# Three shared PSUM banks, 128-row q/k splits and x split from PSUM in an attention block

### Which function is being tuned?

```python
xt = x.reshape(B, C, N).transpose(0, 2, 1)                 # B 16, C 512, N 1024
qkv = (xt @ W_qkv + b_qkv).reshape(B, N, 8, 192)
q, k, v = jnp.split(qkv, 3, axis=-1)
attn = softmax(jnp.einsum('bihd,bjhd->bhij', q, k) * 64 ** -0.5)
res = jnp.einsum('bhij,bjhd->bihd', attn, v).reshape(B, N, 512)
x = (res @ W_out + b_out + xt).transpose(0, 2, 1).reshape(B, C, H, W)
y = relu6(jnp.einsum('rc,bc->br', w_guide, jnp.mean(x, axis=(2, 3))))
y = relu6((jnp.einsum('cr,br->bc', w_fuse, y) - bn_mean) * rsqrt(bn_var + eps) * bn_gamma + bn_beta)
out = x + y[:, :, None, None]
```

### Which lines change?

- The bank of the maxima and the two side banks become three banks that all side work takes in turn: `side_banks` goes through the order of the program and gives each item the bank that has been free longest; a q/k sum holds its bank from its first matmul to the end of its split.
- q and k of a half lie in 128 rows of one bank. ScalarE now writes the high part of both in one instruction and VectorE the low part of both in one; four transfers then bring the parts to where the products want them (k's high part to both halves of `k_twice`, k's low part to `k_low`, q's low part to the lower half of `q_both`).
- Of the eight chunks of x for the next image, four (before: five) are split beside the heads; ScalarE copies such a chunk into a side bank and VectorE subtracts from there. Four (before: three) are split by GpSimd between the images.
- `x_raw` goes; its place is taken by `gate_w`, which holds two chunks of x for part of the image and the gate's weights for the other part. The weights are kept in DRAM and loaded back for every image.
- All eight projections of the third pair of heads are made beside head 7 (before: four beside head 6, four beside head 7). The gate moves from head 2 to heads 1 and 2, the stores and loads of `acc` and the split of the result move by some units.

```diff
-QK_LOW = (2, 1)
+QK_LOW = (1, 1)
+SIDE_BANKS = 3
...
-OUT_AT = {(h, u): (*of, m, bank) for h, of in {3: (0, 0), 4: (0, 1), 5: (1, 0), 6: (1, 1)}.items()
-          for m, (u, bank) in enumerate(((7, 0), (8, 1), (9, 0), (10, 1)))}
-OUT_AT |= {(6, u): (2, 0, m, bank) for m, (u, bank) in enumerate(((11, 0), (13, 0), (14, 1), (15, 0)))}
-OUT_AT |= {(7, u): (2, 1, m, 1) for m, u in enumerate((1, 3, 5, 7))}
-TAIL_OUT_AT = {(h, u): (PAIRS - 1, h, m, bank) for h in range(2)
-               for m, (u, bank) in enumerate(((7, 0), (8, 1), (9, 0), (10, 1)))}
+OUT_AT = {(h, u): (*of, m) for h, of in {3: (0, 0), 4: (0, 1), 5: (1, 0), 6: (1, 1)}.items()
+          for m, u in enumerate((7, 8, 9, 10))}
+OUT_AT |= {(7, u): (2, m // 4, m % 4) for m, u in enumerate((0, 1, 2, 5, 6, 8, 9, 10))}
+TAIL_OUT_AT = {(h, u): (PAIRS - 1, h, m) for h in range(2) for m, u in enumerate((7, 8, 9, 10))}
...
-BOTTOM, JOIN, NORM, RES = (15, 19), (16, 20), (19, 29), (20, 30)
-
-
-X_LOAD_AT = {6: (6, 12), 7: (1, 6, 11)}
-X_AT = {6: (10, 15), 7: (4, 9, 14)}
-X_BESIDE = 5
-
-
-GATE_AT = {(2, 3): ("gate1",), (2, 8): ("gate2",)}
-ADD_GATE_AT, STORE_AT, ACC_AT = (9, 10, 11, 12), (10, 11, 12, 13), (1, 2, 3, 4)
-
+BOTTOM, JOIN, NORM, RES = (15, 19), (16, 20), (19, 29), (23, 32)
+
+
+X_LOAD_AT = {6: (7, 8, 13), 7: (0, 7)}
+X_AT = {6: (11, 14), 7: (3, 7)}
+X_BESIDE, X_EARLY = 4, 5
+
+
+GATE_AT = {(1, 13): ("gate1",), (2, 0): ("gate2",)}
+ADD_GATE_AT = {(2, 3): 0, (2, 6): 1, (2, 9): 2, (2, 12): 3}
+STORE_AT = {(2, 4): 0, (2, 7): 1, (2, 10): 2, (2, 13): 3}
+ACC_AT = {(2, 15): 0, (3, 0): 1, (3, 1): 2, (3, 2): 3}
+
+GATE_W_AT, GATE_KEPT_AT = (0, 3), (0, 15)
...
+SEAM_X = (("v", 0, 0), ("v", 1, 1), ("v", 2, 0), ("v", 2, 1))
...
+def side_banks(seam_order):
+
+
+
+    order, held, table, last_use, before = list(range(SIDE_BANKS)), set(), {}, {}, {}
+    for item in side_order():
+        if item is None:
+            order = [order[i] for i in seam_order]
+            continue
+        k = side_key(item)
+        bank = table.get(k, next(i for i in order if i not in held))
+        table[k] = bank
+        if item[0] == "set_up":
+            continue
+        before.setdefault(k, last_use.get(bank))
+        held.add(bank)
+        if item[0] != "qk" or whole(item):
+            held.discard(bank)
+            order.remove(bank)
+            order.append(bank)
+            last_use[bank] = k
+    return order, table, last_use, before
+
+
+_, SIDE_BANK, SIDE_LAST, SIDE_BEFORE = next(plan for plan in map(side_banks, permutations(range(SIDE_BANKS)))
+                               if plan[0] == list(range(SIDE_BANKS)))
...
-        ps_m = ctx.enter_context(nc.psum_tensor("ps_m", [P, HALF], F32))
-        ps_p = ctx.enter_context(nc.psum_tensor("ps_p", [P, 2, HALF], F32))
+        ps_p = ctx.enter_context(nc.psum_tensor("ps_p", [P, SIDE_BANKS, HALF], F32))
...
+        def x_raw(j):
+
+            return gate_w[:, j % 2, :] if j < X_EARLY else p_raw[:, j - X_EARLY, :]
+
+        def side_bank(item):
+
+            return ps_p[:, SIDE_BANK[side_key(item)], :]
+
+        def evacuated(b, item):
+
+            if item[0] == "qk":
+                return qk_lo_done, n_qk(b, 2 * item[1] + item[2])
+            if item[0] == "max":
+                return max_done, n_max(b, item[1] * MAX_UNITS + item[2])
+            if item[0] == "shift":
+                return top_row_done, n_shift(b, 2 * item[1] + item[2])
+            if item[0] == "den":
+                return den_done, n_head_half(b, 2 * item[1] + item[2])
+            if item[0] == "out":
+                return out_done, n_out(b, out_i(*item[1:]))
+            if item[0] == "x":
+                return x_lo_dve, n_x_dve(b + 1, item[1])
+            if item[0] == "gate1":
+                return y1_done, n_one(b, 0)
+            return y2_done, n_one(b, 0)
...
-            def twice(b, h, half):
-
-                sp.wait_ge(k_hi_done, n_qk(b, 2 * h + half))
+            def spread_high(b, h, half):
+
+                sp.wait_ge(qk_hi_done, n_qk(b, 2 * h + half))
                 cols = (h % 2, half_cols[half])
-                sp.dma_start(k_twice[(slice(0, DK), *cols)].bitcast(F32),
-                             k_twice[(slice(DK, P), *cols)].bitcast(F32)).then_inc(k_in[half], 16)
+                for to in (slice(0, DK), slice(DK, P)):
+                    sp.dma_start(k_twice[(to, *cols)].bitcast(F32),
+                                 q_both[(slice(DK, P), *cols)].bitcast(F32)).then_inc(k_in[half], 16)
+
+            def spread_low(b, h, half):
+
+                i = 2 * h + half
+                cols = (h % 2, half_cols[half])
+                sp.wait_ge(qk_lo_done, n_qk(b, i))
+                sp.dma_start(k_low[(slice(0, DK), *cols)].bitcast(F32),
+                             qk_low[DK:P, :].bitcast(F32)).then_inc(low_out, 16)
+                sp.wait_ge(k_in[half], n_k_dma(b, h))
+                sp.dma_start(q_both[(slice(DK, P), *cols)].bitcast(F32),
+                             qk_low[0:DK, :].bitcast(F32)).then_inc(low_out, 16)
...
-                            twice(b, item[1], item[2])
+                            spread_high(b, item[1], item[2])
+                            spread_low(b, item[1], item[2])
...
             def split_x(b, j):
+                act.wait_ge(x_loaded[j], b * 16)
+                nc.scalar.activation(x_hi[:, j % CK, half_cols[j // CK]], x_raw(j), ACT.Copy).then_inc(x_hi_done, 1)
                 if j < X_BESIDE:
-                    act.wait_ge(x_loaded, n_x_dma(b - 1, j))
+
+                    act.wait_ge(*evacuated(b - 1, SIDE_BEFORE["x", j]))
+                    nc.scalar.activation(side_bank(("x", j)), x_raw(j), ACT.Copy).then_inc(x_bank_done, 1)
...
-                nc.scalar.activation(k_twice[(slice(DK, P), *cols)], ps_p[DK:P, half, :], ACT.Identity,
-                                     bias=b_qk[DK:P, h:h + 1]).then_inc(k_hi_done, 1)
-                nc.scalar.activation(q_both[(slice(0, DK), *cols)], ps_p[0:DK, half, :], ACT.Identity,
-                                     bias=b_qk[0:DK, h:h + 1]).then_inc(qk_hi_done, 1)
+                nc.scalar.activation(q_both[(slice(None), *cols)], side_bank(("qk", h, half)), ACT.Identity,
+                                     bias=b_qk[:, h:h + 1]).then_inc(qk_hi_done, 1)
...
-                nc.vector.tensor_tensor(out=x_lo[cols], in0=x_raw[:, :], in1=x_hi[cols].bitcast(F32),
+                nc.vector.tensor_tensor(out=x_lo[cols], in0=side_bank(("x", j)), in1=x_hi[cols].bitcast(F32),
...
-            def q_low(b, h, half):
-
-                dve.wait_ge(qk_hi_done, n_qk(b, 2 * h + half))
-                cols = (h % 2, half_cols[half])
-                nc.vector.scalar_tensor_tensor(out=q_both[(slice(DK, P), *cols)], in0=ps_p[0:DK, half, :],
-                                               scalar=b_qk[0:DK, h:h + 1],
-                                               in1=q_both[(slice(0, DK), *cols)].bitcast(F32),
-                                               op0=ALU.add, op1=ALU.subtract)
-
-            def k_lower(b, h, half):
-                cols = (h % 2, half_cols[half])
-                nc.vector.scalar_tensor_tensor(out=k_low[(slice(0, DK), *cols)], in0=ps_p[DK:P, half, :],
-                                               scalar=b_qk[DK:P, h:h + 1],
-                                               in1=k_twice[(slice(DK, P), *cols)].bitcast(F32),
+            def qk_lower(b, h, half, prev=True):
+
+                i = 2 * h + half
+                dve.wait_ge(qk_hi_done, n_qk(b, i))
+                if prev or i:
+                    dve.wait_ge(low_out, (b * 2 * HEADS + i) * 32)
+                nc.vector.scalar_tensor_tensor(out=qk_low[:, :], in0=side_bank(("qk", h, half)), scalar=b_qk[:, h:h + 1],
+                                               in1=q_both[:, h % 2, half_cols[half]].bitcast(F32),
                                                op0=ALU.add, op1=ALU.subtract).then_inc(qk_lo_done, 1)
...
+                    for half, at in enumerate(QK_LOW):
+                        for item in beside(*divmod(g - at, UNITS)) if g >= at else []:
+                            if whole(item) and item[2] == half:
+                                qk_lower(b, item[1], half)
...
-                    pe.wait_ge(qk_lo_done, n_qk(b, 2 * h + half))
-                if i in (0, 4):
-                    pe.wait_ge(k_in[kh], n_head_dma(b, h))
-                if h or i:
-                    pe.wait_ge(max_done, n_max(b, h * MAX_UNITS + i - 1))
+                    pe.wait_ge(low_out, n_low_dma(b, 2 * h + half))
+                if i == 4:
+                    pe.wait_ge(k_in[1], n_k_dma(b, h))
+                free(("max", h, i))
                 first = (4 * half + block) * P
-                mm(ps_m[:, :], q_both[:, h % 2, first:first + P], k_twice[:, h % 2, half_cols[kh]],
+                mm(side_bank(("max", h, i)), q_both[:, h % 2, first:first + P], k_twice[:, h % 2, half_cols[kh]],
```

(89 more changed lines are left out.)

156 lines of the change are left out of this document (83 added, 73 removed).

### Where does the old version spend its time?

How to read it: one execution, slowest core, us unless ns; L and a number is a source line. 1 busy time by engine, 2 the same in 40 slices (tenths; PEclk the granted TensorE clock), 3 DMA queues, 4 the chain that set the end, 5 groups by cost and what they waited for, 6 DMA issues and landing times.

```text
span 4651.7 us, 78632 instructions
## 1 busy us (share of the span) xinstructions
PE 4265.5 (92%) x17448; PEld 3157.7 (68%) x17448; DVE 3803.1 (82%) x6368; ACT 3306.2 (71%) x6089; POOL 3174.1 (68%) x2489
## 2 busy tenths in 40 slices
PE   7999999999999999999999999999999999999997
PEld 5666666666766667666666666666666666666665
DVE  6878878788787887878878788787887878888786
ACT  5767767677676776767767677676776767767676
POOL 3867757677576775767757677676775767767676
PEclk9999999999999999999999999999999999999999
DMA  2111112121121211212112121111211112111121
GB/s 73 44 41 59 33 32 63 39 60 33 32 62 40 60 34 30 62 40 62 33 30 63 36 62 40 31 56 38 63 41 40 48 35 62 41 40 48 35 61 37
DMA packets 180045, 213.70 MB, mean 46 GB/s; under 512 B 95408, under 2 KB 96944, under 8 KB 179504
## 3 DMA queue, kind: packets, MB, share of 16 engines
q1 hardware_dynamic: 162224, 176.27, 14.1%
q10 hardware_dynamic: 17280, 31.46, 2.2%
HBM read 105.40 MB, written 34.08 MB: 30 GB/s over the span
## 4 chain that ended last, share of the span: by engine, by line
PE 49%; issue 19%; DVE 15%; ACT 9%; POOL 7%; ACTq 1%; DVEq 0%; DMA 0%; POOLq 0%; SPq 0%
PE ps_p L1015 10%; PE ps_m L1047 6%; PE ps_p L998 6%; PE ps_s L1075 6%; PE ps_s L1076 6%; PE ps_o L1089 5%; PE ps_o L1094 5%; DVE top_half L817 4%; DVE ps_t L872 4%; POOL p_lo L484 3%; PE ps_s L1033 3%; ACT p_raw L659 2%; DVE k_low L803 2%; POOL res L499 2%; DVE q_both L796 1%
## 5 line engine op out<-in xcount | busy, mean ns | idle before, releaser
L484 POOL TENSOR_TENSOR p_lo<-p_raw,p_hi 128x512 fp32r<-128x512 f32 x1792 | 2313.9, 1299 | 1104.0 <-ACT p_raw L659 1025.6
L817 DVE TENSOR_REDUCE top_half<-ps_m 128x1 f32<-128x512 f32 x2048 | 1404.5, 686 | 294.5 <-PE ps_m L1047 282.6
L645 ACT ACTIVATE p_hi<-ps_s 128x512 fp32r<-128x512 f32 x2048 | 1219.5, 595 | 589.0 <-PE ps_s L1076 543.8
L872 DVE TENSOR_TENSOR ps_t<-ps_t,p_raw 128x512 f32<-128x512 f32 x1536 | 1062.9, 692 | 135.8 <-ACT p_raw L659 126.0
L659 ACT ACTIVATE p_raw<-ps_s 128x512 f32<-128x512 f32 x1792 | 1065.7, 595 | 0.0
L1047 PE MATMUL ps_m<-k_twice,q_both 128*128 128x512 f32 x2048 | 877.6, 429 | 169.2 <-DVE top_half L817 139.1
L1075 PE MATMUL ps_s<-q_both,k_twice 128*128 128x512 f32 x2048 | 827.6, 404 | 55.9 <-issue 28.9
L1089 PE MATMUL ps_o<-p_hi,vv 128*128 128x512 f32 x2048 | 817.6, 399 | 0.0
L1094 PE MATMUL ps_o<-p_lo,vv 128*128 128x512 f32 x2048 | 814.3, 398 | 2.3 <-POOL p_lo L484 2.2
L1076 PE MATMUL ps_s<-q_shift,k_low 65*128 65x512 f32 x2048 | 815.1, 398 | 0.0
L1047 PEld LDWEIGHTS ps_m<-k_twice,q_both 128*128 128x128 f32 x2048 | 387.2, 189 | 503.0 <-DVE top_half L817 369.1
(11 more groups left out here) (105 smaller groups left out, 5664.5 us busy)
## 6 DMA issues: line engine op xcount, KB each, us to landing
acc<-in_x_dram SPq DMA_DIRECT2D x66, 512.0 KB, 5.8
k_twice<-k_twice SPq DMA_DIRECT2D x256, 128.0 KB, 2.2
q_shift<-q_both SPq DMA_DIRECT2D x256, 128.0 KB
side<-rcp_dram SPq DMA_DIRECT2D x256, 128.0 KB, 3.2
out_dram<-acc SPq DMA_DIRECT2D x64, 512.0 KB, 3.5
x_raw<-in_x_dram ACTq DMA_DIRECT2D x75, 256.0 KB, 2.9
p_raw<-in_x_dram ACTq DMA_DIRECT2D x45, 256.0 KB, 4.2
q_shift<-q_shift SPq DMA_DIRECT2D x256, 2.0 KB
```

What stands on the lines that cost most here:

```text
L484: nc.gpsimd.tensor_tensor(out=p_lo[:, g % LO_BUFS, :], in0=p_raw[:, g % RAW_BUFS, :], in1=p_hi[:, g % HI_BUFS, :].bitcast(F32), op=ALU.sub ...
L645: nc.scalar.activation(p_hi[:, g % HI_BUFS, :], ps_s[:, g % SCORE_BANKS, :], ACT.Exp, scale=SCALE).then_inc(p_hi_done, 1)
L817: nc.vector.tensor_reduce(out=top_half[:, 4 * half + block, kh:kh + 1], in_=ps_m[:, :], op=ALU.max, axis=AX_X).then_inc(max_done, 1)
L872: nc.vector.tensor_tensor(out=p_sum[:, :] if kt == KT - 1 else ps_t[:, :], in0=ps_t[:, :], in1=p_raw[:, g % RAW_BUFS, :], op=ALU.add).then ...
```

### What were the times without the change?

| What | Before |
|---|---|
| time, median of three runs | 4657.88 us |
| time of the profiled execution | 4653.48 us |
| its span | 4651.7 us |
| TensorE (PE) busy | 4265.5 us, 92% |
| VectorE (DVE) busy | 3803.1 us, 82% |
| ScalarE (ACT) busy | 3306.2 us, 71% |
| GpSimd (POOL) busy | 3174.1 us, 68% |
| instructions of PE, DVE, ACT, POOL | 17448, 6368, 6089, 2489 |
| share of the chain of waits: PE, issue, DVE, ACT, POOL | 49%, 19%, 15%, 9%, 7% |
| DMA traffic | 213.70 MB, 180045 packets |

### Did it help?

Faster: a run takes 4.0% less time than it did.

The changed kernel takes 4468.69 us, the median of four runs (4460.62 to 4479.87), beside 4657.22 us before: a ratio of 0.9595, with a 95% interval from 0.9573 to 0.9617.

A forecast was written before the change was run, and what follows sets the result against it. Where the change acts, TensorE was held up by the engines emptying its PSUM banks, with VectorE setting the pace in heads with maxima and projections. 4658 - 160 - 60 + 40 = 4478 us; predicted 4480 us, range 4370 to 4610.

The forecast's parts named there:

- 40 us of cost: SyncE's queue: four k/q copies per half for one, plus a 2.2 us landing wait before the reciprocal's trip, cost 40 us.
- VectorE sets the pace: Heads with maxima and projections: VectorE waits in order, so part of its and ScalarE's savings reaches the end, some 60 us.
- Three banks, 160 us: TensorE's side work: three banks in turn remove three quarters of 214.7 us of waits on max products and output projections.
- Projections to head 7: Head 6's projections go to head 7, where VectorE has few maxima; no time of its own given.
- The reciprocal behind SyncE's wait: First halves: late reciprocal holds GpSimd, its late p_lo stops TensorE, 246 us against 220 gained, about 4685 us; slower: 0.10.

### Why was the prediction right in its time and wrong in its sum?

It forecast 4480 us and 4468.7 were measured. But it reached this as 220 us of gain (160 from a third bank for the side work, 60 from less work on VectorE and ScalarE) less 40 us of cost (four copies of q and k in place of one, and SyncE's wait for a landing), and the runs show more of both.

**The main cause is the 128-row split, above all on ScalarE.** The change empties a q/k sum (the products that make q and k of half a head, in one PSUM bank) with one 128-row instruction on ScalarE and one on VectorE where two 64-row ones stood. With these put back to 64 rows and all else kept, the kernel took 4671.4 us, beside 4443.5 for the change and 4658.4 before on that chip: the whole gain is gone. With ScalarE's alone put back it took 0.9916 of the time before, against 0.9538: 172 us for 173 us of instructions. VectorE given 173 us of idle instructions right after it had released the bank cost 64 us. (The 0.9538 was measured on another chip than these two runs; by the 0.9595 of the first set of runs both differences would be some 27 us smaller.) VectorE's part was not put back alone; what both cost less what ScalarE's cost leaves it 56 us, or 83 by that ratio. The trace shows where: in the first half of a head, in which both sums are emptied, VectorE and ScalarE have 12.9 and 12.5 us of work in 13.3 us (14.8 and 13.6 in 16.2 before), and VectorE stands in its order until ScalarE is done. With both engines' parts put back, TensorE's max products wait 116.2 us for the bank that a q/k sum holds until its low part is written, 8.3 us in the change.

**"VectorE sets the pace", some 60 us from less work: this step failed.** The prediction held VectorE to be the one that limits, gave ScalarE's saving no time of its own and let 60 us of both reach the end; the split was worth 228 us, and ScalarE's part most of it. An instruction that stands ahead of the exponentials on ScalarE and ahead of VectorE's own part of the same sum cost about its whole duration here. How it does so was not taken apart: with ScalarE's part put back alone, TensorE waits 52.1 us for the low part of the exponentials (20.2 in the change) and 76.6 us for the parts of q and k (56.0), the bank waits for q and k rise from 8.3 to 31.8 us, and the granted clock of TensorE falls from 0.985 to 0.976, an estimated 44 us. The way of q and k is tight: issuing q's low part a few transfers later alone cost 75 us, and raised the max products' wait for it from 31.8 to 124.4 us.

**Three banks, 160 us: the mechanism right, the size dependent.** The products of the row maxima had one bank and waited 139.1 us until VectorE had reduced the one before; these waits are gone. Giving the maxima their own bank again cost 73 us; with the 64-row split back too it cost 156 us (129 by the other ratio). The 160 us were read from a profile in which VectorE was late, and the 128-row split makes it less late. The two terms were not independent and could not simply be added.

**Projections to head 7: named, but given no time.** With four of the third pair's eight projections put back beside head 6, the kernel took 107 us more (80 by the other ratio), where VectorE's adds account for 40 us. A part of that, 23.5 us, is a wait for the low part of the result, whose split the change had moved later as well, so the 107 us are not all the place's.

**40 us of cost: too small.** With banks and split both undone, the rest of the change leaves the kernel at 4828.9 us, 168 us above the one before; a part of this may be the closer order of VectorE's two instructions there. The largest piece found is one the prediction did not name: in head 3 the 2 MB of `acc` loads (the residual x of one image) now stand just ahead of the transfer of the transposed maxima on SyncE's queue. This is the queue in one image after the change (start us, us, engine, line, transfer):

```profile
2078.66 0.96 SPq L408 DMA_DIRECT2D acc<-in_x_dram  x2
2079.73 0.47 SPq L469 DMA_DIRECT2D q_shift<-q_both  x1
2080.39 0.96 SPq L408 DMA_DIRECT2D acc<-in_x_dram  x2
2081.78 0.66 SPq L475 DMA_DIRECT2D q_shift<-q_shift  x1
```

and this the longest pieces of the chain of waits after the change, around the same image (start us, us, what):

```profile
1948.78 4.71 DMA k_twice<-q_both
2081.78 6.97 DMA q_shift<-q_shift
2227.92 4.80 DMA q_both<-qk_low
2360.22 6.94 DMA q_shift<-q_shift
```

A transfer of 2 KB, issued at 2081.78, takes 7 us once per image, because it stands behind 2 MB; TensorE stops for up to 3.7 us. Of the 92.1 us of waits for the transposed maxima 50.4 are this; most of the rest, 33.5 us, lies between the images and in the first half of head 0, and its cause was not looked into. Before, the last of those loads had been issued 4.6 us ahead of the maxima's transfer (2173.35 and 2177.90 in its own trace), now 0.4 us ahead. With the loads cut to 16 columns, which leaves out most of the residual, the kernel took 0.9386 of the time before, 69 us less (95 by the other ratio), and the 50 us of waits were gone. "DMA: Bandwidth & Descriptors" of the Trainium skill says in "Queues, rings and completion order" that each DMA engine takes the descriptors of a ring in order; the trace agrees with that: the 2 KB landed 6.97 us after their issue, with 2 MB issued just ahead of them.

**The reciprocal behind SyncE's wait: seen, and small.** The prediction's strongest way to end slower was that SyncE's wait makes the reciprocal of the denominators late, GpSimd with it, and so TensorE by 246 us. GpSimd waited 69 times for the reciprocal in place of 16 (259.8 us beside 182.4), and TensorE 27.8 us for p_lo, the low part of the exponentials that GpSimd makes, in place of 2.2. Most of GpSimd's wait was absorbed, so the 246 us did not come. Waiting there was also the better of the two orders that were run: with q's low part issued later the kernel took 75 us more.

So the time came out right by luck: a gain and a cost, both taken too small, nearly cancelled. Left open is what makes up the rest of the 168 us; TensorE's waits of 30.5 and 23.3 us for the parts of q and k are two candidates from the trace, not tested.

### What carries over to other kernels?

Before a change with several parts is summed, ask which of its terms feed on the same lateness: here the shared banks were worth 73 us where the engine that empties them was relieved too, and 129 to 156 us where it was not. Look for stretches where two in-order engines are both nearly full and hand work to each other; an instruction taken off the first of the pair was worth about its whole duration here (145 to 172 us for 173), and a 64-row one took as long as a 128-row one (684 and 690 ns on ScalarE). When transfers are added to a queue, look at what bulk now lands just ahead of the small one that an engine waits for.

### What did the hardware show that I had not expected?

The stall of head 3 also lowers TensorE's clock behind it. The stretch in which the acc loads fill the DMA engines, and the two after it, of the changed kernel (windows, columns as above):

```profile
2084.00:2088.00 4.00, 1.17 (x5) 0.60 (x4) 1.84 (x4) 0.84 (x2) 3.38 (x3) 1.00 0.98 319
2088.00:2092.00 4.00, 3.12 (x8) 2.52 (x9) 0.91 (x2) 1.09 (x2) 0.00 (x0) 0.65 0.28 64
2092.00:2096.00 4.00, 4.00 (x17) 3.13 (x17) 3.25 (x7) 2.69 (x5) 1.81 (x2) 0.92 0.15 32
```

After TensorE had worked for only 1.17 of 4 us, the granted clock of the next 4 us is 0.65 on average, a mix of the two levels of 2.4 and 1.2 GHz, and it is 0.92 in the 4 us after that. With the loads cut, the mean granted clock of the whole execution was 0.990 in place of 0.985, an estimated 20 us of full-clock time. The kernel before has such a drop too, in the first half of head 4 (0.91 in its row in the result section). With ScalarE's part of the split put back it was 0.976, with the whole split and the banks put back 0.971.

The subtraction that splits a chunk of x took VectorE 1477 ns with both operands in SBUF, and 686 ns with one of them in PSUM; why was not tested. The copy into PSUM cost ScalarE 596 ns a chunk (35.7 us for 60), so VectorE's saving of some 47 us for these 60 chunks was partly paid on ScalarE.
